# A three-layer fusion block: the experts' 64-slot tile goes first, and the two parts of its h share one stationary operand

**Trace summary.** How to read it: one execution, slowest core, us unless ns; L and a number is a source line. 1 busy time by engine, 2 the same in 40 slices (tenths; PEclk the granted TensorE clock), 3 DMA queues, 4 the chain that set the end, 5 groups by cost and what they waited for, 6 DMA issues and landing times.

```text
span 641.1 us, 14355 instructions
## 1 busy us (share of the span) xinstructions
PE 592.0 (92%) x5062; PEld 553.3 (86%) x5062; DVE 364.5 (57%) x982; ACT 335.8 (52%) x887; POOL 296.5 (46%) x360
## 2 busy tenths in 40 slices
PE   5998999999999989824999999999999999999992
PEld 5997798789977866624999999999999999999991
DVE  5655677778568867771643635536356364463530
ACT  5587588447667735422644626537266273562520
POOL 5002122111624475742665657658575485665322
PEclk9999999999979988955999999999999999999997
DMA  7991101112400100316172360642715417143011
GB/s 209 306 291 69 43 18 50 34 58 79 137 5 30 62 21 1 109 52 211 52 241 35 90 176 9 196 80 51 208 16 173 102 33 223 19 108 36 3 18 25
DMA packets 43719, 58.98 MB, mean 92 GB/s; under 512 B 4864, under 2 KB 32272, under 8 KB 43664
## 3 DMA queue, kind: packets, MB, share of 16 engines
q1 hardware_dynamic: 36624, 48.94, 24.6%
q0 software_dynamic: 7040, 9.34, 8.2%
HBM read 40.73 MB, written 17.53 MB: 91 GB/s over the span
## 4 chain that ended last, share of the span: by engine, by line
PE 84%; DMA 5%; DVE 4%; issue 3%; POOL 2%; SPq 1%; ACT 1%; DVEq 0%; POOLq 0%
PE ps L1631 46%; PE ps L1673 18%; DMA sb_x_in<-in_x 3%; PE ps L1838 3%; PE ps L1797 3%; PE ps L1852 2%; PE ps L1833 2%; PE ps L1743 2%; PE ps L1649 2%; PE ps L1867 1%; PE ps L1813 1%; PE ps L1845 1%; PE ps L1807 1%; POOL xe_rows L908 1%; SPq L729 1%
## 5 line engine op out<-in xcount | busy, mean ns | idle before, releaser
L1631 PE MATMUL ps<-sb_xe_hi,sb_rounded 128*128 128x320 f32 (+1 forms) x1024 | 209.4, 299 | 0.0
L1631 PEld LDWEIGHTS ps<-sb_xe_hi,sb_rounded 128*128 128x128 f32 x1024 | 166.9, 190 | 1.3
L1631 PE MATMUL ps<-sb_xe_lo,sb_rounded 128*128 128x320 f32 (+1 forms) x512 | 151.7, 296 | 0.0
L1673 PE MATMUL ps<-sb_rounded,sb_h_hi 128*128 128x256 f32 (+1 forms) x640 | 117.4, 285 | 0.0
L1214 DVE TENSOR_TENSOR sb_dec<-ps,sb_gate 128x320 f32<-128x320 f32 (+1 forms) x128 | 58.5, 457 | 86.8 <-ACT sb_gate L966 86.8
L1631 PEld LDWEIGHTS ps<-sb_xe_lo,sb_rounded 128*128 128x128 f32 x512 | 97.5, 190 | 0.0
L1673 PEld LDWEIGHTS ps<-sb_rounded,sb_h_hi 128*128 128x128 f32 (+1 forms) x640 | 94.4, 178 | 0.0
L966 ACT ACTIVATE sb_gate<-ps 128x320 f32<-128x320 f32 (+1 forms) x128 | 52.1, 407 | 73.7 <-PE ps L1631 73.2
L1673 PE MATMUL ps<-sb_rounded,sb_h_lo 128*128 128x256 f32 (+1 forms) x320 | 89.9, 281 | 0.0
L832 POOL DMA_INDIRECT out_rows<-sb_att,sb_s_token x40 | 61.5, 1539 | 53.3 <-DVE sb_att L1228 47.5
L1221 DVE TENSOR_TENSOR sb_h_lo<-sb_dec,sb_h_hi 128x320 fp32r<-128x320 f32 (+1 forms) x128 | 73.8, 577 | 0.5
(11 more groups left out here) (181 smaller groups left out, 1019.7 us busy)
## 6 DMA issues: line engine op xcount, KB each, us to landing
sb_x_in<-in_x SPq DMA_DIRECT2D x16, 512.0 KB, 4.5
sb_raw<-in_L_ffn_W SPq DMA_DIRECT2D x16, 512.0 KB, 6.7
sb_x_in<-in_L_ffn_W SPq DMA_DIRECT2D x16, 512.0 KB, 4.4
sb_att<-xe_rows SPq DMA_DIRECT2D x40, 132.5 KB, 2.2
xe_rows<-sb_xr SPq DMA_DIRECT2D x3, 1457.5 KB, 15.9
sb_xn<-in_L_ffn_W SPq DMA_DIRECT2D x8, 512.0 KB, 4.7
sb_h<-in_L_ffn_W SPq DMA_DIRECT2D x8, 512.0 KB, 5.4
out_rows<-sb_h SPq DMA_DIRECT2D x16, 128.0 KB, 1.7
```

The source lines that it names most:

```text
L1631: ins = pe.matmul(out_ap, lhs, rhs, start=(i == 0), stop=(i == n - 1))
L1673: ins = pe.matmul(ps[BANK[s]][0:r, 0:D], hh[:, f, o:o + r], w2s[:, f, ww, :], start=(f == 0 and i == 0), stop=(f == FT - 1 and i == 2))
```

**Timings so far.**

| what | value |
|---|---|
| profiled execution, its own time | 642.83 us |
| its span, first to last instruction | 641.1 us |
| median of the three runs | 643.94 us |
| PE busy | 592.0 us (92%) |
| DVE, ACT, POOL busy | 364.5, 335.8, 296.5 us |
| chain of work that ended last, share of PE | 84% |
| of it L1631 (up and the projections), L1673 (down) | 46%, 18% |

**Computes.**

```python
xf = x.reshape(T, D)                                   # T = 4 x 544 tokens, D = 256
top_v, top_i = jax.lax.top_k(xf @ Wr, 2)               # two of E = 8 experts each
xe = jnp.zeros((E, cap + 1, D)).at[experts, pos_safe].set(xf[tokens])[:, :cap]
h = silu(einsum('ecd,edf->ecf', xe, W1)) * einsum('ecd,edf->ecf', xe, W3)   # F = 1024
ye = einsum('ecf,efd->ecd', h, W2)
out = jnp.zeros((T, D)).at[tokens].add(wk[:, None] * ye[experts, pos])
```

**Change tried.** Three things. (1) In the short cut the 64-slot tile of the first half comes first, and its `down` uses one 128-column stationary operand: columns 0 to 63 are the low parts of h, columns 64 to 127 the high parts of the same slots. `h_hi` is 64 columns wider, the high parts are lifted by 64 columns, and DVE writes the low parts of those slots in front of them. One pass over both parts of W2 then gives low-part rows and high-part rows in one PSUM bank, with 16 matmuls in place of 24 (the product of low by low comes in as well). (2) The two groups of 64 rows are added to `out` by two scatters: `scatter` of rows 0 to 63, and after the third tile `scatter_low`, which first waits until the first has landed. The rows of that tile are loaded twice (`load_xe` 0 is two DMAs of 64 rows), so that both groups have gates. (3) All five order lists are laid out anew, and `LN2_BATCH` of image 3 is (0, 1, 2), (3, 4) in place of (0), (1, 2), (3, 4).

```diff
--- before.py
+++ after.py
@@ -45,144 +45,145 @@
...
-xn2_turn.3.0@4 attn_out.3.4@7 router.3.0@5 attn_out.3.3@6 xn2_turn.3.2@4 xn2_turn.3.1@5 router.3.2@7
-router.3.1@4 rank.3@6 xn2_turn.3.4@5 xn2_turn.3.3@7 router.3.4@4 router.3.3@5 rank.4@7 counts@6
...
@@ -254,11 +255,10 @@
 
 
 LN1_BATCH = [(4, 0, 1), (2, 3)]
-LN2_BATCH = [[(0,), (1, 2), (3, 4)], [(0, 1), (2, 3, 4)], [(0, 1, 2), (3, 4)], [(0,), (1, 2), (3, 4)]]
+LN2_BATCH = [[(0,), (1, 2), (3, 4)], [(0, 1), (2, 3, 4)], [(0, 1, 2), (3, 4)], [(0, 1, 2), (3, 4)]]
 ROUNDS = [(0, 5), (5, 10), (10, 15), (15, 18), (18, 20)]
 ACT_BANKS = (1, 0, 0, 2)
 TM = max(g1 - g0 for g0, g1 in ROUNDS)
-
 
 def batch_of(m, b, c):
     return next(k for k, cs in enumerate(LN1_BATCH if m == 0 else LN2_BATCH[b]) if c in cs)
@@ -282,18 +282,22 @@
 HALF = FT // 2
 W2_AT = {0: [1, 2], 1: [3], 2: [4], 3: [5], 4: [6], 5: [7]}
 NEXT_EXPERT = {"load_w13", "w13_split", "load_xe", "xe_turn"}
-TRANSFERS = {"load_w13": 2}
+TRANSFERS = {"load_w13": 2, ("load_xe", 0): 2}
 
 
 class Cut:
 
     def __init__(self, widths):
         self.halves = [(0, widths[0]), (widths[0], widths[1])]
-        self.tiles = [(at + r, min(P, width - r)) for at, width in self.halves for r in range(0, width, P)]
-        self.half_of = [h for h, (_, width) in enumerate(self.halves) for r in range(0, width, P)]
+        short = [width % P if width % P == P // 2 else P for width in widths]
+        self.tiles = [(at + max(0, r), min(P, r + P, width - r)) for (at, width), s in zip(self.halves, short)
+                      for r in range(s - P, width, P)]
+        self.half_of = [int(o >= widths[0]) for o, _ in self.tiles]
         self.last = [max(n for n, h in enumerate(self.half_of) if h == half) for half in range(2)]
         self.slots = sum(widths)
-        self.fetched = [P if r == P // 2 else r for _, r in self.tiles]
+        self.twice = [n for n, (_, r) in enumerate(self.tiles) if r == P // 2]
+        self.fetched = [P if n in self.twice else r for n, (_, r) in enumerate(self.tiles)]
+        self.lift = P // 2 * len(self.twice)
         self.body = self.expert_body()
         self.ahead = [("load_w13", 0)] + [("w13_split", f) for f in range(HALF)] + [("load_w13", 1)] + \
                      [("w13_split", f) for f in range(HALF, FT)]
@@ -317,6 +321,8 @@
         steps += [("h_split", FT - 1, 1), ("w13_split", FT - 2), ("w13_split", FT - 1)]
         for n in range(len(self.tiles)):
             steps += [("down", n), ("scatter", n), ("xe_turn", n)]
+            if n == 2:
+                steps += [("scatter_low", m) for m in self.twice]
         return steps + [("scattered",)]
 
 
@@ -470,11 +476,11 @@
             xn_hi = sb("xn_hi", [P, DT, LP], F32R, stack=inner)
             xn_lo = sb("xn_lo", [P, DT, LP], F32R, stack=inner)
         with ExitStack() as inner:
-            h_hi = sb("h_hi", [P, FT, CAP], F32R, stack=inner)
+            h_hi = sb("h_hi", [P, FT, CAP + P // 2], F32R, stack=inner)
             h_lo = sb("h_lo", [P, FT, CAP], F32R, stack=inner)
             xe_hi = sb("xe_hi", [P, DT, CAP], F32R, stack=inner)
             xe_lo = sb("xe_lo", [P, DT, CAP], F32R, stack=inner)
-            assert 2 * (FT + DT) * CAP <= 4 * DT * L + 4 * DT * L + 2 * NC * 24 * HD + 2 * DT * LP
+            assert 2 * (FT + DT) * CAP + FT * P // 2 <= 4 * DT * L + 4 * DT * L + 2 * NC * 24 * HD + 2 * DT * LP
 
         att_flat = att[:, :, :, :, :].rearrange("p r j n t -> p (r j n t)")
         xe = att_flat[:, 0:NT * RW].rearrange("p (n d) -> p n d", n=NT)
...
@@ -685,8 +691,15 @@
                     n = a[0]
                     wait(sp, "pe", ex, ("xe_turn", n), 1)
                     wait(sp, "dve", ex, ("take",))
-                    o, r = ex.cut.tiles[n][0], ex.cut.fetched[n]
-                    made(sp.dma_start(xe[0:r, n, :], xe_rows[bass.ds(nxt * CAP + o, r), :]), "sp", s)
+                    o, r = ex.cut.tiles[n]
+                    if s not in TRANSFERS:
+                        made(sp.dma_start(xe[0:r, n, :], xe_rows[bass.ds(nxt * CAP + o, r), :]), "sp", s)
+                    elif n in ex.cut.twice:
+                        for i in range(2):
+                            made(sp.dma_start(xe[i * r:(i + 1) * r, n, :], xe_rows[bass.ds(nxt * CAP + o, r), :]), "sp", s)
+                    else:
+                        for at, m in ((0, r // 2), (r // 2, r - r // 2)):
+                            made(sp.dma_start(xe[at:at + m, n, :], xe_rows[bass.ds(nxt * CAP + o + at, m), :]), "sp", s)
 
             def expert_steps(ex):
                 for s in ex.steps:
@@ -831,7 +844,16 @@
                     settle(pool)
                     pool.indirect_dma_start(
                         out_rows, bass.IndirectOffsetOnAxis(ap=s_token[0:r, n:n + 1], axis=0),
-                        ye[0:r, n, :], None, compute_op=ALU.add).then_inc(ready["rows_added"], 16)
+                        ye[0:r, n, :], None, compute_op=ALU.add).then_inc(
+                            ready["first_added" if n in ex.cut.twice else "rows_added"], 16)
+                elif kind == "scatter_low":
+                    n = a[0]
+                    r = ex.cut.tiles[n][1]
+                    pool.wait_ge(ready["first_added"], (ex.i + 1) * 16)
+                    settle(pool)
+                    pool.indirect_dma_start(
+                        out_rows, bass.IndirectOffsetOnAxis(ap=s_token[0:r, n:n + 1], axis=0),
+                        ye[r:2 * r, n, :], None, compute_op=ALU.add).then_inc(ready["rows_added"], 16)
                 elif kind == "scattered":
 
                     pool.wait_ge(ready["rows_added"], (ex.i + 1) * (16 * len(ex.cut.tiles)))
...
@@ -970,7 +992,7 @@
                     cols = slice(at, at + width)
                     wait(act, "dve", ex, ("up", f, half))
                     wait(act, "pe", ex, ("down", ex.cut.last[half]), 1)
-                    made(act.activation(h_hi[:, f, cols], dec_flat[:, cols], ACT.Copy), "act", s)
+                    made(act.activation(h_hi[:, f, ex.cut.lift + at:ex.cut.lift + at + width], dec_flat[:, cols], ACT.Copy), "act", s)
 
             def expert_steps(ex):
                 if ex.i is None:
@@ -1217,12 +1239,17 @@
                     f, half = a
                     wait(dve, "act", ex, s)
                     at, width = ex.cut.halves[half]
-                    cols = slice(at, at + width)
-                    made(dve.tensor_tensor(h_lo[:, f, cols], dec_flat[:, cols], h_hi[:, f, cols].bitcast(F32),
-                                           ALU.subtract), "dve", s)
+                    lift = ex.cut.lift
+                    pieces = [(at, at + width, h_lo)]
+                    if lift and half == 0:
+                        pieces = [(lift, width, h_lo), (0, lift, h_hi)]
+                    for a0, a1, low in pieces:
+                        ins = dve.tensor_tensor(low[:, f, a0:a1], dec_flat[:, a0:a1],
+                                                h_hi[:, f, lift + a0:lift + a1].bitcast(F32), ALU.subtract)
+                    made(ins, "dve", s)
                 elif kind == "down":
                     n = a[0]
-                    r = ex.cut.tiles[n][1]
+                    r = ex.cut.fetched[n]
                     wait(dve, "pe", ex, s)
                     wait(dve, "dve", ex, ("take",))
                     made(dve.tensor_scalar(ye[0:r, n, :], ps[BANK[s]][0:r, 0:D], s_gate[0:r, n:n + 1], None,
@@ -1663,14 +1690,21 @@
                     n = a[0]
                     o, r = ex.cut.tiles[n]
                     half = ex.cut.half_of[n]
+                    low_too = n in ex.cut.twice
                     wait(pe, "pool", ex, ("w2_split", FT - 1))
                     for f in range(FT):
                         if f == FT - 1:
                             wait(pe, "dve", ex, ("h_split", f, half))
                         elif f == 0:
                             wait(pe, "dve", ex, ("h_split", FT - 2, half))
+                        if low_too:
+                            for ww in range(2):
+                                ins = pe.matmul(ps[BANK[s]][:, 0:D], h_hi[:, f, 0:2 * r], w2s[:, f, ww, :],
+                                                start=(f == 0 and ww == 0), stop=(f == FT - 1 and ww == 1))
+                            continue
                         for i, (hh, ww) in enumerate(((h_hi, 0), (h_hi, 1), (h_lo, 0))):
-                            ins = pe.matmul(ps[BANK[s]][0:r, 0:D], hh[:, f, o:o + r], w2s[:, f, ww, :],
+                            ho = o + (ex.cut.lift if hh is h_hi else 0)
+                            ins = pe.matmul(ps[BANK[s]][0:r, 0:D], hh[:, f, ho:ho + r], w2s[:, f, ww, :],
                                             start=(f == 0 and i == 0), stop=(f == FT - 1 and i == 2))
                     made(ins, "pe", s)
```

(19 more changed lines are left out.)

238 lines of the change are left out of this document (120 added, 118 removed).

**Estimate beforehand.** PE was taken to bound the experts, the order of steps stage one. From the profiled 642.83 us, -7.6 + 0.8 + 1.4 + 1.1 + 0.5 - 1.3 = -5.1 gave 637.7 us, range 631 to 643.

**After the run.** New time over old: 0.9948, so faster.

The changed kernel took 639.04 us (median of seven runs), the kernel before 642.71 in the same seven rounds: a ratio of 0.9948, 95% interval 0.9934 to 0.9962, or -3.7 us. That is inside the forecast range and on the forecast side, at the very edge of what I had called distinguishable, and 1.4 us short of the -5.1 of the sum. The profiled execution took 639.58 us where that of before took 642.83: -3.25.

What follows compares the result with a forecast made beforehand.

Steps and rivals of the forecast that it cites:

- part 3: Experts, `h_split` at `take` (f = 4): two DVE pieces can be held up by POOL, +1.4 us (0 to 4.2).
- part 4: End of the last expert: six scatters crowd on POOL, so the last one starts +1.1 us later (0.5 to 1.7).
- Parts 1 and 2: Experts' first tile: 16 matmuls for 24, -7.6 us; its shorter `down` waits for `h_split` of f = 7, +0.8.
- the first rival: At `take`, both pieces, or the second and CAST, held up by POOL: 4.2 instead of 1.4, 640.5 us; chance 0.12.
- Part 5: Before the first expert: a sixth load of rows on SP delays the tiles behind it, +0.5 us.
- Part 6: End of stage one: new order lists take `ln2_newton` and `slots` off DVE's chain, -1.3 us (-5.6 to +2.5).
- The clock rival: Stage one: PE waits behind `w13_split`, its clock stays low until 268, 651 us; chance 0.08.
- The layout: Rival at stage one: the new lists take back part of the gain, +2.5 instead of -1.3, 641.5 us; chance 0.12.
- The low ends: Most favourable ends of all terms together, given as -12.0 us (630.8 us).
- the high ends: Least favourable ends of all terms together, given as +2.9 us (645.7 us).
- part 2's late piece: Second `h_split` piece of f = 7, if as long as 256 columns: 0.25 us late, times 8, high end 2.0.

**Why the prediction was right, and where it was off.**

The side, the likeliest case and the main mechanisms held. One term (part 3) was half of what it had to be, one (part 4) was right in size for a wrong cause, and 3.7 of the 5.1 us came.

- **Parts 1 and 2, forecast -6.8, measured -7.2.** From the first `down` of an expert to the next up product it is 14.34 to 14.42 us (367.89 to 382.31, say) where it was 15.3; the last expert gains 0.88 as well. The first tile's 1.94 us are 0.05 above 16 x 0.118, so the wait for f = 7 costs at most 0.05 each, not 0.1.
- **Part 3, forecast +1.4, measured about 2.6.** This is the step that failed: "for the other f, DVE's idle time covers a piece of 0.17". The piece takes 0.52 on average, because in 36 of 64 cases it is held up by a POOL instruction of its own, and two multiplications an expert come too late: 0.35 to 0.39 us in each of six experts (+2.2), and about 0.4 in the first, whose way from its first up product to its first `down` is 28.1 us on average in five profiles with two pieces and 27.7 in eight with one, though each group spreads by 0.8 to 0.9, so this 0.4 is the weakest figure of the sum. The mechanism was the one of the first rival, the size lies between the likeliest value and that rival's 4.2, and the place in the change was not `take`: there the piece took over the wait that CAST had before. By the Trainium skill (SBUF — State Buffer, "Who interferes with whom"), where a DVE instruction with two SBUF inputs meets a GpSimd one that reads SBUF, whoever issues first keeps the shared ports for a whole instruction and the other one blocks. The trace agrees: a piece of 64 columns took 0.21 to 0.22 us 28 times and 0.75 to 0.76 us 36 times, and nothing between.
- **Part 4, forecast +1.1, measured 1.4 in the profiled pair and 1.1 on average.** The sum named crowded scatters that make the last one start late. It was not late at all (0.80 us after DVE as before), since queued scatters came 1.7 to 2.1 us apart. Of the 1.4 behind its start, 0.65 is POOL's DRAIN, longer by 0.08 for each scatter of the program, and 0.76 a later landing. In the five profiles with the change's order of scatters the span ends 11.9 to 12.9 us after the last start (mean 12.4), in the four with the experts of before 11.3 on average. That the number came out is luck.
- **Part 5, forecast +0.5, measured 0.7 to 0.8** (9.17 against 8.43, and 8.69 against 7.88 with the old lists). The first transposes start 2.9 us after the first load is issued (295.94 against 293.01), where it was 2.2.
- **Part 6, forecast -1.3, measured -0.8 by two ratios that are not clear of the noise.** On average 1.2 us are there at the last row scatter, with the clock as a possible part; 0.5 are lost again, most of it between that scatter's start and the first load, which the sum did not follow. `ln2_newton` is off the chain, as forecast, and the first up product stood at 299.35 (299.18 before), since the second load ate the gain.
- **The other rivals.** The clock rival did not come: 0.95 in 180 to 244 and 0.82 in 244 to 280, against 0.88 and 0.88, and no 8 us between 240 and 272 below 0.79. The layout lost nothing on balance, either.
- **Slips in the working.** The low ends add up to -12.2 and the high ends to +3.3, where the prediction has -12.0 and +2.9; the clock rival decides from 8.1 us, not 8.3; and part 2's late piece is 0.14 late by its own figures (369.90 against 369.76), 0.24 with the 0.1 for the semaphore. None changes the forecast.

The sum with what was measured: -7.2 + 2.6 + 1.1 + 0.7 - 0.7 = -3.5, or -3.2 with part 4 by the profiled pair. The profiled pair differs by 3.25 and the medians by 3.7.

**What to carry to other kernels.**

Where POOL reads SBUF at the same time, do not take the price of a DVE instruction that is cut in two from its columns: each piece can wait for a POOL instruction of its own, and the second piece of 64 columns cost 0.52 us where its columns are worth 0.22. If an operand needs a value in a second place, let an engine that stays out of that contention write it again: 64 copies on ScalarE cost less than 64 cuts on DVE. And a wait that a profile puts at one instruction moves to its neighbour when a new instruction comes ahead of it, so look for the loss at every place with the same two engines at work, not only where the old wait stood. At the end of a program, count the indirect DMAs of all of it: each one more made POOL's DRAIN 0.08 us longer.

**What was not expected of the hardware.**

- A DVE subtraction of 64 columns: 0.22 us alone, 0.76 behind a POOL instruction, nothing between, 0.52 on average.
- Two queued scatters start 1.7 to 2.1 us apart at the end of the program, with PE's tiles 2.84 apart; 2.26 in the middle of it was no fixed price.
- POOL's DRAIN at the end of the program took 6.68 us with 80 indirect DMAs issued, 7.25 with 87 and 7.33 with 88, to 1 ns the same in every profile with the same number; four unused semaphores did not lengthen it.
